# Expert rounds: four buffers of sent rows and four of raw weights, in the memory of shared unit 1's kept products

**Trace summary.** One profiled execution on the slowest core, in us unless ns is written; L12 is line 12 of the kernel. 1 busy time (PEld: TensorE's weight loads), 2 busy tenths in 40 slices (PEclk: granted clock), 3 DMA queues, 4 the chain that ended last, 5 costly groups with the idle time before them and its releaser, 6 DMA issues. The chain is left out here.

```text
span 2197.6 us, 31621 instructions
## 1 busy us (share of the span) xinstructions
PE 1827.8 (83%) x11154; PEld 1591.8 (72%) x11154; DVE 1412.0 (64%) x2529; ACT 1032.3 (47%) x2078; POOL 847.3 (39%) x900
## 2 busy tenths in 40 slices
PE   3899999999988999889869978889389883699990
PEld 1788888888867787777657867668167672699990
DVE  3455556555426896555657955557599587488877
ACT  4244334433322444444455444335387452588872
POOL 0223233222211036666510356665321031688745
PEclk7999999999997999899869989889599965799995
DMA  5000000000022215555453145445610013488847
GB/s 201 1 1 11 10 10 0 10 10 10 10 97 99 98 45 145 156 158 158 137 177 116 47 114 155 155 140 147 226 48 1 1 58 115 139 279 275 260 161 237
DMA packets 145940, 231.62 MB, mean 105 GB/s; under 512 B 28050, under 2 KB 103060, under 8 KB 140820
## 3 DMA queue, kind: packets, MB, share of 16 engines
q1 hardware_dynamic: 122196, 165.47, 23.0%
q0 software_dynamic: 23616, 64.52, 10.0%
HBM read 174.07 MB, written 55.33 MB: 104 GB/s over the span
## 5 line engine op out<-in xcount | busy, mean ns | idle before, releaser
L160 POOL TENSOR_TENSOR spare_g<-neg_half 128x1 f32<-128x1 f32 x80 | 20.1, 251 | 643.9 <-ACT a_sg L509 137.4
L149 PE MATMUL bank<-gT_hi,w_hi 128*128 128x512 f32 x592 | 255.8, 432 | 12.3 <-issue 9.3
L149 PE MATMUL bank<-gT_lo,w_hi 128*128 128x512 f32 x592 | 245.6, 415 | 12.9 <-issue 12.7
L149 PE MATMUL bank<-gT_hi,w_lo 128*128 128x512 f32 x592 | 246.0, 416 | 6.2 <-issue 5.6
L1634 POOL DMA_INDIRECT b_kept<-sent,b_scatter_i x168 | 176.5, 1050 | 137.2 <-DVE sent L1451 93.9
L1627 POOL DMA_INDIRECT got<-b_rows,b_gather_i x168 | 169.4, 1008 | 89.3 <-issue 48.2
L1422 DVE TENSOR_TENSOR gT_lo<-bank,gT_hi 128x512 fp32r<-128x512 f32 x148 | 98.7, 691 | 145.9 <-issue 63.0
L1260 ACT ACTIVATE m_hi<-gs 128x512 fp32r<-128x512 f32 x116 | 72.9, 632 | 195.7 <-DVE gs L1429 88.4
L149 PEld LDWEIGHTS bank<-gT_hi,w_lo 128*128 128x128 f32 x592 | 118.2, 200 | 45.7 <-issue 18.0
L149 PEld LDWEIGHTS bank<-gT_hi,w_hi 128*128 128x128 f32 x592 | 118.7, 200 | 39.7 <-issue 15.6
L149 PE MATMUL bank<-w_hi,m_lo 128*128 128x256 f32 x464 | 132.6, 286 | 15.1 <-issue 14.8
(11 more groups left out here) (451 smaller groups left out, 5679.2 us busy)
## 6 DMA issues: line engine op xcount, KB each, us to landing
v_raw<-in_units SPq DMA_DIRECT2D x39, 1024.0 KB
w_raw<-in_units SPq DMA_DIRECT2D x92, 256.0 KB
w_raw<-b_folded SPq DMA_DIRECT2D x44, 256.0 KB
b_rows<-x SPq DMA_DIRECT2D x16, 512.0 KB, 2.9
got<-b_rows SPq DMA_DIRECT2D x16, 512.0 KB, 3.9
close_back<-b_kept SPq DMA_DIRECT2D x16, 512.0 KB, 8.6
d_back<-d_kept SPq DMA_DIRECT2D x16, 512.0 KB, 5.2
got<-b_kept SPq DMA_DIRECT2D x12, 512.0 KB, 5.6
```

The costliest lines, as they stand in the source:

```text
L149: ins = pe.matmul(out, a, b, start=first and n == 0, stop=last and n == of - 1)
L160: eng.tensor_tensor(b.spare_g[:, i:i + 1], b.neg_half[:, 0:1], b.neg_half[:, 0:1], ALU.mult)
```

**Starting point.**

- median of 3 runs: 2198.67 us (2195.8 to 2216.06)
- profiled execution: 2199.37 us, span 2197.6 us
- busy share of the span: PE 83%, PEld 72%, DVE 64%, ACT 47%, POOL 39%
- sort steps, first round: about 867 to 1098 us
- sort steps, second round: about 1310 to 1548 us
- 900 to 950 us: PE busy 44.27 us, granted clock 0.90, DVE 29.62, ACT 21.79, POOL 34.23, DMA share 0.58, 171 GB/s
- 1350 to 1400 us: PE busy 44.59 us, granted clock 0.86, DVE 29.26, ACT 21.08, POOL 29.38, DMA share 0.50, 150 GB/s
- raw weights: 256 KB a matrix, 768 KB a step

**Reference program.**

```python
# _L0_ffn_ref: x (4096, 256), H = I = 256, E = 6 experts, NS = 2 shared units, TOPK = 2
for j in range(C):
    residual = xf
    gate = xf @ router_W[j] + router_b[j]
    _, ids = top_k(gate + gate_bias[j], 2)
    weights = softmax(where(selected, gate, -inf))
    h = einsum('nh,ehi->eni', xf, exp_Wup) + exp_bup
    h = silu(einsum('eni,eij->enj', h, exp_Wg) + exp_bg) * h
    eo = einsum('eni,eih->enh', h, exp_Wdown) + exp_bdown
    combined = einsum('ne,enh->nh', weights, eo)
    s = (xf @ share_Wup + share_bup).reshape(-1, NS, I)
    s = silu(s @ share_Wg + share_bg) * s
    share_out = (s @ share_Wdown + share_bdown).sum(axis=1)
    y = residual + combined + share_out
    xf = y * rsqrt(mean(y * y) + EPS) * norm_w[j]
```

**Patch.**

`shared` is used only in the new and old steps, and lies idle in the sort steps. The change puts two more buffers of `sent` (4 x 256 elements of a partition each, from element 0 on) and two more raw weight buffers (3 x 512 each, from element 2048 on) into it, so that there are four of each. The ring of raw buffers is planned in `raw_uses`: the two dense units keep buffers 0 and 1, the sorted blocks turn through all four. Loads into buffers 2 and 3 wait, once a round, for the last old step's use of `shared`; new steps of the second round wait for the last weights and the last scatters of the first.

```diff
--- before.py
+++ after.py
@@ -37,6 +37,7 @@
 CLOSE_BUFS = 4
 TURN_COLS = 8
 BACKS = 3
+SENDS = 4
 AHEAD = 6
 LN_EPS, RMS_EPS = 1e-5, 1e-6
 BIG = 3.0e38
@@ -70,6 +71,22 @@
 OUTS = STEPS - NB
 ROUTE_AT, COUNT_AT, INVERT_AT, GATES_AT = NB - 2, NB - 1, NB + 1, NB + 5
 COLS = PICKS * NT
+RAWS = 4
+
+
+def raw_uses():
+
+    turns, latest, seen = [], {}, [0] * RAWS
+    for q in range(R0 * LB):
+        n = q % LB
+        i = n if n < 2 else (n - 2) % RAWS
+        turns.append((i, seen[i], latest.get(i)))
+        seen[i] += 1
+        latest[i] = q
+    return turns, seen
+
+
+RAW_TURN, RAW_SEEN = raw_uses()
 DISP = {}
 _n = 0
 for _name, _w in (("iota", P), ("iotaq", NQ), ("turn", COLS), ("before", P), ("p1", 1), ("thr", N // BS), ("thr_d", N // BSD), ("blk", max(NBB, NBD)), ("slot", NQ), ("reset", EP * NT)):
@@ -966,22 +983,26 @@
 
     def first_mats(n):
         q = q0 + n
-        if q >= 2:
-            sp.wait_ge(r.wu_lo.sem, r.wu_lo.at(q - 2))
+        i, _, previous = RAW_TURN[q]
+        if previous is not None:
+            sp.wait_ge(r.wu_lo.sem, r.wu_lo.at(previous))
+        if i >= 2 and n < 2 + RAWS:
+            sp.wait_ge(r.joined.sem, r.joined.at(rnd * NB + NB - 1))
         if n >= 2:
             expert[n] = bass.ds(sp.value_load(b.expert_i[0:1, n - 2:n - 1], min_val=NS, max_val=U0 - 1), 1)
-        sp.dma_start(b.w_raw[q % 2][:, 0:WM], d["units0"][expert[n], :, 0:WM].squeeze(0)).then_inc(r.loaded[q % 2].sem, 16)
+        sp.dma_start(b.w_raw[i][:, 0:WM], d["units0"][expert[n], :, 0:WM].squeeze(0)).then_inc(r.loaded[i].sem, 16)
         if q < 2:
             sp.wait_ge(r.folded.sem, r.folded.at(q))
-            sp.dma_start(b.w_raw[q][:, WM:2 * WM], b.up_turned[:, q, :]).then_inc(r.loaded[q % 2].sem, 16)
+            sp.dma_start(b.w_raw[q][:, WM:2 * WM], b.up_turned[:, q, :]).then_inc(r.loaded[i].sem, 16)
         else:
-            sp.dma_start(b.w_raw[q % 2][:, WM:2 * WM], dram.folded[expert[n], :, :].squeeze(0)).then_inc(r.loaded[q % 2].sem, 16)
+            sp.dma_start(b.w_raw[i][:, WM:2 * WM], dram.folded[expert[n], :, :].squeeze(0)).then_inc(r.loaded[i].sem, 16)
 
     def last_mat(n):
         q = q0 + n
-        if q >= 2:
-            sp.wait_ge(r.wd_lo.sem, r.wd_lo.at(q - 2))
-        sp.dma_start(b.w_raw[q % 2][:, 2 * WM:3 * WM], d["units0"][expert[n], :, WM:2 * WM].squeeze(0)).then_inc(r.loaded_d[q % 2].sem, 16)
+        i, _, previous = RAW_TURN[q]
+        if previous is not None:
+            sp.wait_ge(r.wd_lo.sem, r.wd_lo.at(previous))
+        sp.dma_start(b.w_raw[i][:, 2 * WM:3 * WM], d["units0"][expert[n], :, WM:2 * WM].squeeze(0)).then_inc(r.loaded_d[i].sem, 16)
 
     def biases(n):
         kg = rnd * NBB + n - 2
@@ -999,8 +1020,8 @@
         sp.wait_ge(r.bias_folded.sem, r.bias_folded.at(0))
         sp.dma_start(dram.bias_cols.rearrange("e p n -> p e n"), b.bias_cols[:, :, :]).then_inc(r.fold_kept.sem, 16)
     if rnd == 1:
-        for par in range(2):
-            sp.wait_ge(r.scattered[par].sem, r.scattered[par].at((NBB - 1 - par) // 2))
+        for i in range(SENDS):
+            sp.wait_ge(r.scattered[i].sem, r.scattered[i].at(uses_of(NBB, SENDS, i) - 1))
         for t in range(BACKS):
             fetch_sync(sp, b, r, dram.kept[0], t)
     for t in range(NB):
@@ -1208,7 +1229,8 @@
 
     def rounded(sig, done, st, lo, hi):
         loaded = r.loaded_d if lo == 2 * WM else r.loaded
-        act.wait_ge(loaded[st.load % 2].sem, loaded[st.load % 2].at(st.load // 2))
+        i, turn, _ = RAW_TURN[st.load]
+        act.wait_ge(loaded[i].sem, loaded[i].at(turn))
         index = (lambda step: step.out) if done is r.down_ps else (lambda step: step.i)
         if st.before is not None and index(st.before) is None:
             act.wait_ge(r.wd_lo.sem, r.wd_lo.at(st.load - 2))
@@ -1216,7 +1238,7 @@
             act.wait_ge(done.sem, done.at(index(st.before)))
         elif st.load >= 2:
             act.wait_ge(done.sem, done.at(rnd * (OUTS if done is r.down_ps else STEPS) - 1))
-        act.activation(b.w_hi_flat[st.load % 2][:, lo:hi], b.w_raw[st.load % 2][:, lo:hi], ACT.Copy).then_inc(sig.sem, 1)
+        act.activation(b.w_hi_flat[st.load % 2][:, lo:hi], b.w_raw[i][:, lo:hi], ACT.Copy).then_inc(sig.sem, 1)
 
     def up_weights(st):
         rounded(r.wu_hi, r.up_ps, st, 0, WM)
@@ -1246,6 +1268,11 @@
             if st.out is None:
                 if rnd == 1 and o == 0:
                     act.wait_ge(r.joined.sem, r.joined.at(st.n - NB))
+                    act.wait_ge(r.wd_lo.sem, r.wd_lo.at(LB - 1))
+                    act.wait_ge(r.wu_lo.sem, r.wu_lo.at(LB - 1))
+                    if 2 + st.n - NB < SENDS:
+                        i = 2 + st.n - NB
+                        act.wait_ge(r.scattered[i].sem, r.scattered[i].at(uses_of(NBB, SENDS, i) - 1))
             elif st.out > st.first_out:
                 act.wait_ge(r.m_lo.sem, r.m_lo.at(st.out - 1, o + 1))
             act.activation(product_of(b, st)[:, o, :], B[2 + o][:, :], ACT.Silu, bias=b_bias(b, st, 1, o)).then_inc(r.sg.sem, 1)
@@ -1403,7 +1430,7 @@
 
     def low(hi, lo, st, a, z):
         v.wait_ge(hi.sem, hi.at(st.load))
-        v.tensor_tensor(b.w_lo_flat[st.load % 2][:, a:z], b.w_raw[st.load % 2][:, a:z], f32(b.w_hi_flat[st.load % 2][:, a:z]), ALU.subtract).then_inc(lo.sem, 1)
+        v.tensor_tensor(b.w_lo_flat[st.load % 2][:, a:z], b.w_raw[RAW_TURN[st.load][0]][:, a:z], f32(b.w_hi_flat[st.load % 2][:, a:z]), ALU.subtract).then_inc(lo.sem, 1)
 
     def up_weights(st):
         low(r.wu_hi, r.wu_lo, st, 0, WM)
@@ -1438,8 +1465,8 @@
             v.tensor_tensor(b.m_lo[st.par][:, o, :], b.gs[:, o, :], f32(b.m_hi[st.par][:, o, :]), ALU.subtract).then_inc(r.m_lo.sem, 1)
 
     def send(st):
-        if st.kind == "sort" and st.n >= 2:
-            v.wait_ge(r.scattered[st.n % 2].sem, r.scattered[st.n % 2].at(st.n // 2 - 1))
+        if st.kind == "sort" and st.n >= SENDS:
+            v.wait_ge(r.scattered[st.n % SENDS].sem, r.scattered[st.n % SENDS].at(st.n // SENDS - 1))
         if st.kind == "old":
             v.wait_ge(r.row_kept[st.n % 2].sem, r.row_kept[st.n % 2].at(st.n // 2))
         for i in range(2):
@@ -1448,7 +1475,7 @@
                 y = tile_of(b, st.n)[:, 2 * i * D:2 * (i + 1) * D]
                 v.tensor_tensor(y, y, B[4 + i][:, :], ALU.add).then_inc(r.o.sem, 1)
             else:
-                v.tensor_tensor(b.sent[st.n % 2][:, 2 * i:2 * i + 2, :], B[4 + i][:, :].rearrange("p (c n) -> p c n", c=2), mid(b.w_b2[st.n % 3], 2), ALU.add).then_inc(r.o.sem, 1)
+                v.tensor_tensor(b.sent[st.n % SENDS][:, 2 * i:2 * i + 2, :], B[4 + i][:, :].rearrange("p (c n) -> p c n", c=2), mid(b.w_b2[st.n % 3], 2), ALU.add).then_inc(r.o.sem, 1)
 
     if rnd == 0:
         far(0)
@@ -1631,7 +1658,7 @@
         g.wait_ge(r.o.sem, r.o.at(sort_out(kg)))
         for c in range(QB):
             q = k * QB + c
-            g.indirect_dma_start(dram.kept[rnd], bass.IndirectOffsetOnAxis(b.scatter_i[:, q:q + 1], 0), b.sent[kg % 2][:, c, :], None).then_inc(r.scattered[kg % 2].sem, 16)
+            g.indirect_dma_start(dram.kept[rnd], bass.IndirectOffsetOnAxis(b.scatter_i[:, q:q + 1], 0), b.sent[kg % SENDS][:, c, :], None).then_inc(r.scattered[kg % SENDS].sem, 16)
 
     for t in range(NB):
         if rnd == 0:
@@ -1673,8 +1700,8 @@
 
 
 def close_sync(sp, b, s, r, d, dram):
-    for par in range(2):
-        sp.wait_ge(r.scattered[par].sem, r.scattered[par].at((2 * NBB - 1 - par) // 2))
+    for i in range(SENDS):
+        sp.wait_ge(r.scattered[i].sem, r.scattered[i].at(uses_of(2 * NBB, SENDS, i) - 1))
 
     def old_rows(t):
         if t >= CLOSE_BUFS:
@@ -2628,6 +2655,8 @@
                 b.junk = sb(over, "junk", [P, 2, D])
             hot_buffers(sc, "b", NQB, COLS // 4)
             b.shared = sb(sc, "shared", [P, NB, KD, TB])
+            b.sent += [b.shared[:, i, :, :].rearrange("p k n -> p (k n)").rearrange("p (c n) -> p c n", c=QB) for i in range(SENDS - 2)]
+            b.w_raw += [b.shared.rearrange("p e k n -> p (e k n)")[:, 2048 + i * 3 * WM:2048 + (i + 1) * 3 * WM] for i in range(RAWS - 2)]
             bB = Names(b)
         b.mod = b.mods[1]
 
@@ -2688,9 +2717,11 @@
         rb.fetched = [signal(f"moe_fetched{i}", 16 * PICKS) for i in range(BACKS)]
         rb.reloaded = [signal(f"moe_reloaded{i}", 16) for i in range(4)]
         rb.loaded, rb.loaded_d, rb.row_kept = ([signal(f"moe_{n}{i}", per) for i in range(2)] for n, per in (("loaded", 32), ("loaded_d", 16), ("row_kept", 16)))
-        rb.closing = [sig.again(uses, 48) for sig, uses in [(q, 4) for q in rb.reloaded] + [(q, LB) for q in rb.loaded + rb.loaded_d]]
+        rb.loaded += [s.load_x0.again(1, 32), s.load_x.again(1, 32)]
+        rb.loaded_d += [s.silu_c[i].again(1, 16) for i in range(2)]
+        rb.closing = [sig.again(uses, 48) for sig, uses in [(q, 4) for q in rb.reloaded] + [(q[i], RAW_SEEN[i]) for q in (rb.loaded, rb.loaded_d) for i in range(2)]]
```

(4 more changed lines are left out.)

**After the run.** Change in run time: -0.39%.

The kernel after took 2196.95 us (median) against 2202.43 us for the one before, measured side by side: a ratio of 0.9961, 95% interval 0.9943 to 0.9979. One of the 20 runs of the kernel after took 4344.38 us, in a slow state, and the ratios here leave such runs out. A ratio is not exactly the quotient of the two medians (that is 0.9975 here); the text goes by ratios and their intervals. The profiled execution took 2197.48 us, span 2195.7 us.

The account below looks back on a forecast made before the run. TensorE was taken to bound the sorted steps. From 2198.7 us, 7 us for sent rows and 2 us for low-clock time came off, raw weights and added waits counting nothing: 2190 us, 8 times in 10 between 2160 and 2214 us.

Parts of the forecast that it names:

- 2 us of low-clock time: Sorted steps: less time at the low granted clock was to take 2 us off the kernel.
- The waits on remote before sent rows could be waits for scatters, and four buffers return 7 us of them: VectorE in both rounds: at most 20.7 us of waits could be for scatters; a third, 7 us, was counted as gain.
- The raw weights return nothing, as nothing waits for them: Weight loads in sorted steps: roundings follow without ScalarE idling and loads are there when wanted, so no gain was counted.
- a danger of 24 us: Gaps inside TensorE's products: weights in one burst a step lengthen them by half of 48 us, giving 2223 us.
- the opposite sign: Gaps inside TensorE's products: weight transfers that come earlier and spread otherwise could take 30 us off.
- The stalls: TensorE's gaps inside products, 24.1 us in 42 pieces: no buffer waited for, untouched; possibly instructions arriving late behind bulk transfers.
- The size of the stall: Sorted steps: 11.3 us against 9.3 us undisturbed, so about 2.0 us a step, 40 us a round, 80 us in both.

**Why the prediction had the right size for a wrong reason.**

The prediction said that about 2 us of each sorted step of 11.3 us is stall, that four buffers of sent rows give back some 7 us of it and 2 us of low-clock time, that four buffers of raw weights give nothing, and that the kernel ends at 2190 us, 0.4% faster. It ended at 0.9961 (0.9943 to 0.9979) of the time before. The size was right, by luck: the gain was credited to the half of the change that returned nothing, and the half that was counted as nothing brought all of it.

**The main cause.** The gain comes from when SyncE issues the weight loads. With the four raw weight buffers alone the kernel was at 0.9944 (0.9925 to 0.9963) of the time before, with the four buffers of sent rows alone at 1.0017 (0.9995 to 1.004). With the four raw buffers kept, but each load held back until the weights of two blocks before had been split, as two buffers force it, it was at 0.9991 (0.9968 to 1.0013). So it is neither room for sent rows nor where the weights lie. Waiting for weights has no part in it: before the change and after it one wait of 0.3 us stands at the weights. What goes with the earlier issue is less idle time inside TensorE's products. Summed over both rounds (850 to 1080 and 1310 to 1546 us) it was 47.1 us before the change, 48.9 us with the sent rows alone and 46.8 us with the loads held back, but 38.4 us with the raw weights alone and 40.3 us with the whole change. That is one trace of each kernel, and the rounds differ (in the kernel after the first gained 5.6 us, the second 1.2 us). Why loads issued in one group, behind the sent rows, disturb less than loads spread over the step is not settled by these runs.

**"The waits on remote before sent rows could be waits for scatters, and four buffers return 7 us of them": wrong.** This is the step that failed. Four buffers of sent rows alone returned nothing (1.0017, 0.9995 to 1.004). The timeline of VectorE in the kernel before shows most of the reason without any run:

```profile
880.44 0.69 DVE L1451 TENSOR_TENSOR sent<-bank,w_b 128x512 f32<-128x512 f32 x1 [3.33 <-remote]
...
1004.59 0.69 DVE L1451 TENSOR_TENSOR sent<-bank,w_b 128x512 f32<-128x512 f32 x1 [3.51 <-remote]
...
1039.53 0.69 DVE L1451 TENSOR_TENSOR sent<-bank,w_b 128x512 f32<-128x512 f32 x1 [2.11 <-remote]
```

These three, 8.95 us of the 10.5 us in that round, are second halves of a block's sent rows, and the code has the wait for a scatter ahead of the first half; ahead of the second stands only the wait for TensorE's product of that half. The one at 880.44 us is of block 1, which waits for no scatter at all. In both rounds together 13.1 us of the 20.8 us stand before second halves. The other 7.7 us stand before first halves, each of them 13 us or more after the last scatter from the same buffer had been issued; when a scatter landed the trace doesn't show, so for these it is the run that decides. In the trace after, 13.8 us of such waits are left with four buffers. A wait for a scatter did appear once the stalls were gone: with half of the gathers replaced by other GpSimd work VectorE idled 15.2 us in both rounds until scatters had landed, while TensorE had no gap inside its products. So the ring of two was not what held up the kernel before, and it is close to being waited for in a faster one.

**"The raw weights return nothing, as nothing waits for them": the observation holds, the conclusion failed.** The rounding of weights never waited for a load, in either trace. But the four raw buffers alone gave 0.9944 (0.9925 to 0.9963), about 12 us. The conclusion did not follow, since a ring of buffers that holds nothing back on the path still sets when SyncE issues transfers. The prediction saw this (SyncE would wait at the biases and issue in one burst a step; the trace has 139.9 us of it after) and took it as a danger of 24 us, with the opposite sign as a remark. The opposite sign was the case, at less than half of the 30 us that it allowed for.

**The stalls: right that no buffer is waited for in them, wrong on bulk transfers.** The prediction supposed TensorE's instructions late behind bulk transfers. Loading an eighth of the weights' bytes left the time at 0.9989 (0.9965 to 1.0014), and a quarter of the gathered bytes left it at 0.9997 (0.997 to 1.0023). Leaving out two of four gather instructions a block gave 0.954 (0.9508 to 0.9572), and putting other GpSimd work in their place 0.9461 (0.9427 to 0.9495). So the stalls go with how many indirect DMAs GpSimd issues (eight a step, 1.28 us apart in the timeline, 10.2 us of each 11.3 us step), not with the bytes moved nor with GpSimd being busy. Whether they go with the number or with an unbroken run of them isn't separated: in both kernels with fewer gathers six are issued a step, often behind one another and then with a pause or other work of some 2 us.

The Trainium skill, "DMA: Bandwidth & Descriptors", section "SWDGE vs HWDGE vs iDMA", says that descriptors of DMAs from GpSimd are computed in software and written to rings in SBUF, unlike those of SyncE. The runs agree as far as the stalls go with these DMAs and not with their bytes. They don't tell whether an instruction counts or its 128 rows: a quarter of each row also cut the packets of GpSimd's queue from 23616 to 20928, two thirds of the cut that half of the gathers made (19584), and gained nothing. By which path the stalls reach the other engines they don't show.

**The size of the stall.** The prediction took 9.3 us for each of a round's 20 steps without stall, and so 40 us of stall a round. With half the gathers replaced by other work a round took 178.5 us, with TensorE busy without a gap from 900 to 1000 us: by that the stall was 47 us a round, 94 us in two, not 80. In the middle of the round a step still took 9.3 us there; it is the ends that are shorter (7.0 us for the first step, 6.4 and 3.5 us for the last two; in the kernel before the last took 3.2 us). In the traces that kernel is 111 us shorter than the one before. Besides the 94 us, another 7 us fall before the first sent rows (860.1 us against 867.1) and 14.5 us between the rounds (208.8 us from the last sent rows of the first to the first of the second, against 223.3), where a round's first gathers are issued; 4.5 us are lost behind the rounds. Of all that the change recovered about 9 us by the ratio, 5 us by the two medians.

**What to carry to other kernels.**

Before giving a ring more buffers, ask whether its wait ever came last: the order of the waits in the code and the last use of the same buffer in the timeline tell it. A ring that is never waited for on the path can still move the time, by when it lets a DMA queue issue. Where TensorE has gaps inside one product and other engines are late with their inputs ready, count the indirect DMAs that GpSimd issues: fewer of them is where the time is (here 4.6% for two fewer of eight a step, 0.4% for the buffers). How to do with fewer, such as by larger ones, was not tried here; the kernels with fewer leave out half of the gathered rows.

**What the runs showed of the hardware.**

- Two fewer of eight indirect DMAs a step took 101 us off the median (2208.17 to 2106.86 us). In the traces 72 us of it lie between the first and the last sent rows of the two rounds, 1.8 us a step. With 128x384 GpSimd products in their place the median was another 15 us lower (2091.94 us). Why isn't known; that breaking up the indirect DMAs helps is a guess that no run tried by itself.
- A stall reaches all compute engines. In the kernel before ScalarE took the first of two transposed banks at 941.24 us and the second only at 944.07 us, though TensorE had finished both transposes at 940.69 us, which is all that the code has the second one wait for (timeline, all engines):

```profile
939.66 1.03 PE L1118 MATMUL bank<-ident,got 128*128 128x128 f32 x8
...
941.24 0.60 ACT L1235 ACTIVATE gT_hi<-bank 128x512 fp32r<-128x512 f32 x1
...
944.07 0.60 ACT L1235 ACTIVATE gT_hi<-bank 128x512 fp32r<-128x512 f32 x1 [2.23 <-remote]
```

- Instruction fetches of about 16 KB (9 packets, 0.15 MB in the queue between 850 and 1100 us) fell at 888, 915 and 943 us, and TensorE's gaps began at 893, 920 and 947 us. The Trainium skill, "Runtime: NRT & Kernel Launch", section "Instruction fetch mechanics", has such blocks of 16 KiB fetched ahead with a cost that is mostly hidden. The block size agrees with this trace. A fetch alone makes no stall: every kernel here has 71 packets in that queue over its span, and with half of the gathers replaced by GpSimd products they fell near 898, 919, 940 and 961 us while TensorE was busy for 100 of the 100 us from 900 to 1000. Whether a fetch together with GpSimd's indirect DMAs does was not tried, and stays open.
- A stall costs clock behind it: in the kernel before the granted clock was 0.50 (the 1.2 GHz level) from 952 to 956 us, after 4 us in which TensorE had been busy for 1.97 us, and back at 1.00 by 960 us.
